# Matmuls of zeros by TensorE in the waits of an eight-layer transformer kernel

## The chip, the cores and the metric

The kernel runs on the eight cores of one Trainium2 chip: two dies, cores 0 to 3 and cores 4 to 7. Each core has a matrix engine (TensorE, PE in the rows), VectorE (DVE), ScalarE (ACT), GpSimd (POOL) and the DMA queues that SyncE (SP) issues. The metric is the time of one execution in microseconds (us) on the slowest core; lower is better. A core's span is the time from its first instruction to its last.

## The reference

Two sequences of 1024 tokens with 128 features go through four transformer layers. Each layer is an attention and a feed-forward part, each with a layer norm ahead and a residual sum behind:

```python
x = x + _L0_attn_ref(_layernorm(x), ...)   # causal linear attention, gated keys
x = x + _L0_ffn_ref(_layernorm(x), ...)    # both products on values rounded to 4-bit blocks of 16
x = x + _L1_attn_ref(_layernorm(x), ...)   # 8 heads of 64, a norm of its own behind
x = x + _L1_ffn_ref(_layernorm(x), ...)    # 15 experts, top 3, and a shared one
x = x + _L2_attn_ref(_layernorm(x), ...)   # 16 heads of 8, key blocks dropped by a threshold
x = x + _L2_ffn_ref(_layernorm(x), ...)    # ternary weights
x = x + _L3_attn_ref(_layernorm(x), ...)   # 16 heads of 8, rotary, causal
x = x + _L3_ffn_ref(_layernorm(x), ...)    # 8 experts, top 2
```

Nothing of this uses the values that the change computes.

## The kernel before

Four cores share one sequence and run the same program. Nearly all of it is computed by each of the four; the causal attention and the last experts take a quarter of the tokens per core (the tiles `x_own`, `x_norm_t_own`). There is no exchange between cores.

A core goes through the layers one block at a time. A block (`nc.Block()`) holds one function per engine, and the next begins when all engines have ended theirs, so the slowest engine of each block sets its end. The stages in order, with the lines at which the profile shows them:

- `layer_norm` (L179 to L257), nine times. VectorE takes the moments of the eight 128-token tiles (L179, L183), ScalarE the root (L240), VectorE the inverse in six small steps, then VectorE and ScalarE normalise (L208, L246). Where the next stage wants the features on the partitions (`transpose=True`, seven times), TensorE turns the tiles, four and four (L273), into banks 0 and 1, and ScalarE copies each bank out (L255, L257). The last such norm has only two tiles. Where it doesn't (`transpose=False`, ahead of the fp4 stage and behind the wide attention), TensorE does nothing.
- `linear_attention`, whose first work on TensorE is the projection L709; `fp4_mlp`; `wide_attention`, first projection L997; `add_normed` (three VectorE operations, L1323 to L1327).
- `route`: TensorE multiplies the gate weights (the logits, L308), VectorE and ScalarE then pick the experts (up to L344) while TensorE has nothing to do. Twice.
- `gated_experts`: TensorE first turns the expert weights of the tokens (L393), then per expert six products (L52 to L54), bias products for the first two chunks (L402), and the second layer (L414). ScalarE's gate (L453) is one instruction per expert and chunk. Twice, at 512 and at 256 columns.
- `blocked_prepare` and `blocked_attention`, whose last quad of heads ends in a chain of small steps on the five engines, each waiting for the one ahead; `ternary_mlp`; `rotated_prepare` (L1689, L1704); `causal_attention`.

In `fp4_mlp`, VectorE rounds values in twelve steps, each counted on the semaphore `step`. `tail(g)` on TensorE waits for all twelve, turns `fp_h` (L1465), ScalarE copies the turned tiles out (L1516), and TensorE multiplies them with the down weights (L1472).

In `blocked_attention`, the loop `after_steps()` walks what is left of the last quad. Its items are, in this order on TensorE: `counts` (L2657), the last values, `expand` (L2611), `sel` (L2628), `lsum` (L2601), `lq` (L2651), `counts`, `turn` (L2664), `expand`, `sel`, `turn`, `over` (L2669), `project` (L2673), `over`, `project`. `values(item)` and `ring(item)` first claim a PSUM bank (a wait until the bank's last reader is done) and then wait for the item's input.

## Time and profile before

| | |
|---|---|
| median of 3 runs | 937.41 us (934.77 to 937.66) |
| the profiled execution | 942.42 us |
| its span, slowest core (4) | 940.6 us |
| spans of the eight cores | 923.8 to 940.6 us |
| mean granted TensorE clock, by core | 0.835 to 0.850 |
| TensorE busy on core 4 | 720.8 us, 77% |
| VectorE, ScalarE, GpSimd busy | 619.0, 479.1, 110.9 us |

### The profile page before, as it was taken

What the parts mean: (1) busy time and instruction counts of PE and PEld (TensorE: products, weight loads), DVE (VectorE), ACT (ScalarE), POOL (GpSimd) and SP (SyncE); (2) the same over time, 40 slices, a digit from 0 to 9 for tenths busy, and PEclk for the clock granted to TensorE, in tenths of its full rate; (3) what the DMA queues carried; (4) which work ended last, traced back from release to release, by engine and by line L of the source; (5) the groups of instructions that cost most, each with busy time, mean ns of one, the idle gap of its engine ahead of it and who ended that gap; (6) DMA issues with size and microseconds to landing.
All of it is one profiled execution on the core that took longest, in us unless ns stands there. A gap on an engine that the chain in (4) does not pass through costs nothing. (4 is left out here: it accounts for less than half of the span.)

```text
span 940.6 us, 18057 instructions; the slowest of 8 cores (923.8 to 940.6 us)
## 1 busy us (share of the span) xinstructions
PE 720.8 (77%) x7182; PEld 448.2 (48%) x7188; DVE 619.0 (66%) x1275; ACT 479.1 (51%) x879; POOL 110.9 (12%) x164
## 2 busy tenths in 40 slices
PE   5746577799999972999762589899997856757858
PEld 2623534555555542788640134454443544622438
DVE  4879664566666656798853898777882137248637
ACT  3455353566666632232261289787888613132642
POOL 0000010011111100322020010201102003000013
PEclk9857688699999995699975599999999966577979
DMA  2000010000000004000047100000000002036000
GB/s 66 1 1 1 22 42 1 2 1 1 1 2 2 1 1 145 1 1 1 9 136 183 36 1 1 2 3 2 3 2 2 3 14 80 20 110 193 2 2 7
DMA packets 21009, 25.95 MB, mean 28 GB/s; under 512 B 3243, under 2 KB 16573, under 8 KB 20798
## 3 DMA queue, kind: packets, MB, share of 16 engines
q1 hardware_dynamic: 20926, 24.79, 9.2%
q8 instruction: 58, 0.95, 0.4%
q14 instruction: 25, 0.20, 0.1%
HBM read 18.76 MB, written 5.24 MB: 26 GB/s over the span
## 5 line engine op out<-in xcount | busy, mean ns | idle before, releaser
L2858 DVE TENSOR_REDUCE blm_tops<-psum 128x16 f32<-128x1024 f32 x128 | 150.5, 1218 | 29.5 <-PE psum L2551 29.0
L2708 ACT ACTIVATE blm_e<-psum 128x512 f32<-128x512 f32 x256 | 136.2, 618 | 6.6 <-PE psum L2575 4.9
L1177 ACT ACTIVATE wide_e<-psum,wide_minus_top 128x1024 f32<-128x1024 f32 x64 | 71.7, 1120 | 58.3 <-DVE wide_minus_top L1263 58.3
L1263 DVE TENSOR_REDUCE wide_minus_top<-psum 128x1 f32<-128x1024 f32 x64 | 75.4, 1220 | 23.2 <-PE psum L1035 23.2
L1268 DVE COPY wide_et<-psum 128x512 f32<-128x512 f32 x64 | 44.2, 691 | 46.5 <-PE psum L1053 46.5
L2551 PE MATMUL psum<-blk_k_stack,blk_q_stack 64*128 64x512 bf16 x256 | 55.1, 427 | 25.3 <-DMA blk_k_stack<-rows_blk 12.9
L2590 PE MATMUL psum<-blm_e,blk_v 128*32 128x256 f32 x1024 | 70.8, 395 | 0.3 <-ACT blm_e L2708 0.3
L2575 PE MATMUL psum<-blk_q_stack,blk_k_stack 64*128 64x256 bf16 x512 | 56.7, 285 | 16.8 <-ACT blk_ut L2727 11.1
L1053 PEld LDWEIGHTS psum<-identity,wide_e 64*128 64x128 f32 x1024 | 42.8, 147 | 32.0 <-issue 29.8
L1071 PE MATMUL psum<-wide_et,wide_v 128*64 128x512 f32 x224 | 55.3, 614 | 0.4
L273 PE MATMUL psum<-identity,x_norm 128*128 128x128 f32 x50 | 14.8, 449 | 51.4 <-DVE x_norm L208 51.4
L453 ACT ACTIVATE moe_gated<-psum,moe_w 128x512 f32<-128x512 f32 x34 | 23.4, 689 | 57.3 <-PE psum L54 57.3
L46 POOL TENSOR_TENSOR moe_w_part<-moe_w,moe_w_part 128x256 fp32r<-128x256 f32 x33 | 23.9, 728 | 220.9 <-DVE moe_w_part L41 220.9
L1053 PE MATMUL psum<-identity,wide_e 64*128 64x64 f32 x1024 | 49.5, 237 | 0.2
L2575 PEld LDWEIGHTS psum<-blk_q_stack,blk_k_stack 64*128 64x128 bf16 x512 | 19.3, 96 | 63.6 <-ACT blm_e L2708 33.1
L1035 PE MATMUL psum<-wide_k_high,wide_q_high 64*128 64x512 f32 x128 | 36.1, 527 | 14.9 <-ACT wide_e L1177 11.2
L414 PE MATMUL psum<-moe_w,moe_prod 128*128 128x128 f32 x336 | 46.5, 280 | 0.7 <-issue 0.4
L414 PEld LDWEIGHTS psum<-moe_w,moe_prod 128*128 128x128 f32 x336 | 45.1, 196 | 3.7 <-issue 1.0
L52 PE MATMUL psum<-moe_x_part,moe_w_part 128*128 128x512 f32 (+1 forms) x100 | 42.6, 426 | 4.6 <-DVE moe_w_part L41 4.3
L2727 ACT COPY blk_ut<-psum 128x512 f32<-128x512 f32 x64 | 38.7, 605 | 13.4 <-PE psum L2590 12.8
L1182 ACT COPY wide_et<-psum 128x512 f32<-128x512 f32 x64 | 37.6, 588 | 10.3 <-PE psum L1053 9.5
L2590 PEld LDWEIGHTS psum<-blm_e,blk_v 128*32 128x32 f32 x1024 | 27.2, 111 | 29.0 <-ACT blm_e L2708 12.0
(400 smaller groups left out, 1496.2 us busy)
## 6 DMA issues: line engine op xcount, KB each, us to landing
moe_w<-in_l1f_weights_dram SPq DMA_DIRECT2D x4, 774.0 KB, 8.9
moe_w<-in_l3f_weights_dram SPq DMA_DIRECT2D x4, 768.0 KB, 7.8
rows_blk<-blk_ut SPq DMA_DIRECT2D x4, 384.0 KB, 3.0
blk_l2a_consts<-in_l2a_consts_dram SPq DMA_DIRECT2D x1, 1089.0 KB, 5.0
rows_blk<-blk_ut SPq DMA_DIRECT2D x4, 256.0 KB, 3.2
blk_q_stack<-rows_blk SPq DMA_DIRECT2D x8, 128.0 KB, 2.8
blk_k_stack<-rows_blk SPq DMA_DIRECT2D x8, 128.0 KB, 2.8
rot_k_stack<-rows_rot SPq DMA_DIRECT2D x8, 128.0 KB, 2.9
```

Source lines behind the costliest of these rows:

```text
L52: pe.matmul(out, left_high, right_high, start=True, stop=False)
L414: mm = pe.matmul(y_ps[n % 2][:, j * P:(j + 1) * P], prod[n % (lag + 1)][:, j * P:(j + 1) * P], w[:, e, 2 * P:3 * P], start=True, stop=True)
L1053: mm = pe.transpose(turn_ps[j][:, k * dh:(k + 1) * dh], e[h][rows, k // TPC ^ swap, at:at + P], c.ident[rows, dh * j:dh * j + dh])
L1071: mm = pe.matmul(u_ps[dh * h:dh * h + dh, :], v[:, b * TPB + k, at:at + dh], et[half % 2][:, h, k, :], start=(k == 0), stop=(k == TPB - 1))
L1177: act.activation(e[h][:, :, :], score_ps(T, h), ACT.Exp, bias=minus_top[:, T, h:h + 1], accum_out=l[:, T, h:h + 1]).then_inc(exp_ready, 1)
L1263: dve.tensor_reduce(minus_top[:, T, h:h + 1], score_ps(T, h), AX.XY, ALU.max, negate=True).then_inc(top_ready, 1)
L1268: dve.tensor_copy(turned_to(T, h, 0), by_key_tile(turn_ps[0])).then_inc(et_dve, 1)
L2551: mm = pe.matmul(out[:, h, :], q_stack[rows_of(h), gp, t * P:(t + 1) * P], k_stack[rows_of(h), gp, lo:lo + BANK], start=True, stop=True)
L2575: mm = pe.matmul(out[h][:, at:at + 2 * P], k_stack[rows_of(h), gp, keys], q_stack[rows_of(h), gp, q], start=True, stop=inside)
L2590: mm = pe.matmul(av_ps[32 * j:32 * j + 32, h * 2 * P:(h + 1) * 2 * P], v_window(n, 2 * p + h, 4 * half + j), e[(16 * n + part) % 3][:, h, ...
L2708: act.activation(out, shared("exp", n, x, h), ACT.Exp, scale=SCALE).then_inc(exp_done, 1)
L2858: dve.tensor_reduce(tops[n % 2][:, 2 * p:2 * p + 2, t, lo // BLK:(lo + BANK) // BLK], src.rearrange("p h (b j) -> p h b j", j=BLK), AX.X, ...
```

## The change

A helper issues matmuls of a bfloat16 tile of zeros, 128x128 stationary and 128x512 moving, into a PSUM bank that nobody reads before it is written anew. It is called in six kinds of places: eight ahead of the turns in a transposing norm and four behind them; twelve in a norm that doesn't transpose; eight in `add_normed`; ten behind the routing logits; in the fp4 stage's last `tail`, three behind each of the steps 4 to 11 of VectorE's twelve, 24 in all; and in the last quad of the blocked attention, two ahead of each item but `av`, between the claim of the bank and the wait for the input, 28 in all. Together 188 matmuls per core. VectorE clears the tile of zeros in the first block, where it waits for the identity's DMA.

```diff
+        self.zeros = self.sbuf(ctx, "zeros", [P, BANK], BF16)
...
+def hold_clock(pe, c, out, count):
+
+    for _ in range(count):
+        pe.matmul(out, c.zeros[:, 0:P], c.zeros[:, :], start=True, stop=True)
...
+            dve.memset(c.zeros[:, :], 0.0)
...
+        if not transpose:
+            @block.tensor
+            def _(pe):
+                hold_clock(pe, c, c.bank(7), 12)
+
         if transpose:
             @block.tensor
             def _(pe):
+                hold_clock(pe, c, c.bank(7), 8)
                 for t in range(tiles):
...
                     pe.transpose(c.bank(t // TPC)[:, (t % TPC) * P:(t % TPC + 1) * P], dst[:, t, :],
                                  c.ident[:, :]).then_inc(turned, 1)
+                hold_clock(pe, c, c.bank(7), 4)
...
+            hold_clock(pe, c, c.bank(7), 10)
...
+        @block.tensor
+        def _(pe):
+            hold_clock(pe, c, c.bank(7), 8)
...
+                if g == CHUNKS - 1:
+                    for k in range(4, FP4_STEPS):
+                        pe.wait_ge(step, (of_h + g) * FP4_STEPS + k)
+                        hold_clock(pe, c, c.bank(4), 3)
                 pe.wait_ge(step, (of_h + g + 1) * FP4_STEPS)
...
-            def values(item):
+            def values(item, idle=0):
                 av_ps, = claim_shared(item)
+                hold_clock(pe, c, av_ps, idle)
...
-            def ring(item):
+            def ring(item, idle=0):
                 out = claim(*item)
+                hold_clock(pe, c, out[:, 0, :], idle)
...
-                    values(item)
+                    values(item, 0 if item[0] == "av" else 2)
                 else:
-                    ring(item)
+                    ring(item, 2)
```

TensorE's instructions from the end of the fp4 stage through the norm ahead of the wide attention, in the changed kernel (L1489 and L1496 are its numbers for L1465 and L1472, L287 for L273; x24 counts instructions of one form in a row, and the branch is the end of a block):

```order
L1496 MATMUL psum<-fp_down,fp_ht 128x128 x12
L111 MATMUL psum<-zeros 128x512 x24
L1489 MATMUL psum<-identity,fp_h 128x128 x8
L1489 MATMUL psum<-identity,fp_h 96x128 x4
L1496 MATMUL psum<-fp_down,fp_ht 128x128 x12
L1422 UNCONDITIONAL_BRANCH
L279 UNCONDITIONAL_BRANCH
L111 MATMUL psum<-zeros 128x512 x8
L287 MATMUL psum<-identity,x_norm 128x128 x8
L111 MATMUL psum<-zeros 128x512 x4
L161 UNCONDITIONAL_BRANCH
```

Before, the turns of `fp_h` followed the first L1472 directly, and the norm's block held the eight turns alone.

TensorE's instructions in the last part of the blocked attention, in the kernel before:

```order
L2651 MATMUL psum<-blk_l2a_tables,x_norm_t 128x4 x4
L2657 MATMUL psum<-blk_hot,blm_big 64x2 x4
L2659 MATMUL psum<-blm_big_own,blk_hot 128x16
L2664 MATMUL psum<-identity,x_norm_t 128x128 x4
L2611 MATMUL psum<-blm_keep,blk_hot 128x8 x8
L2628 MATMUL psum<-blk_ut,blm_sel 8x64 x64
```

And the same items in the changed kernel:

```order
L2677 MATMUL psum<-blk_l2a_tables,x_norm_t 128x4 x4
L111 MATMUL psum<-zeros 128x512 x2
L2683 MATMUL psum<-blk_hot,blm_big 64x2 x4
L2685 MATMUL psum<-blm_big_own,blk_hot 128x16
L111 MATMUL psum<-zeros 128x512 x2
L2690 MATMUL psum<-identity,x_norm_t 128x128 x4
L111 MATMUL psum<-zeros 128x512 x2
L2635 MATMUL psum<-blm_keep,blk_hot 128x8 x8
L111 MATMUL psum<-zeros 128x512 x2
L2652 MATMUL psum<-blk_ut,blm_sel 8x64 x64
```

A pair of zeros stands ahead of each item; where two items followed each other without a wait, as `turn` and `expand` here, the pair now stands between them.

## Rows read from the trace of the kernel before

**Rows 1.** Page, parts 1 and 2: busy share; granted clock in 40 slices.
```profile
PE 720.8 (77%) x7182; PEld 448.2 (48%) x7188; DVE 619.0 (66%) x1275; ACT 479.1 (51%) x879; POOL 110.9 (12%) x164
...
PEclk9857688699999995699975599999999966577979
```

**Rows 2.** Spans and mean granted clock of two cores.
```profile
core 1: 932.3 us, clock 0.842
...
core 4: 940.6 us, clock 0.835
```

**Rows 3.** Busy time by stretch, core 4: window and length, engines, PEclk, DMA.
```profile
14.10:20.20 6.10, 6.09 (x7) 2.50 (x8) 3.50 (x10) 2.57 (x3) 0.00 (x0) 1.00 0.13 53
20.20:24.30 4.10, 4.04 (x10) 1.52 (x8) 1.37 (x4) 3.09 (x6) 0.00 (x0) 1.00 0.00 0
...
122.30:126.00 3.70, 3.66 (x5) 1.61 (x6) 2.65 (x2) 0.00 (x0) 2.57 (x1) 0.50 0.01 2
...
368.00:371.70 3.70, 3.56 (x16) 3.48 (x16) 0.19 (x1) 1.28 (x1) 0.00 (x0) 0.50 1.05 385
378.20:392.20 14.00, 13.95 (x42) 10.88 (x43) 9.39 (x17) 3.71 (x5) 6.24 (x8) 0.50 0.00 1
392.20:405.00 12.80, 12.80 (x78) 11.35 (x78) 11.13 (x34) 3.84 (x6) 3.15 (x4) 1.00 0.00 0
...
758.80:772.80 14.00, 10.68 (x156) 9.20 (x156) 3.11 (x7) 0.59 (x1) 0.25 (x1) 0.50 0.01 2
819.40:825.70 6.30, 6.26 (x20) 4.74 (x21) 0.00 (x0) 0.37 (x1) 0.00 (x0) 0.50 0.00 0
```

**Rows 4.** Timeline: start, length, instructions; pairs of a 128x512 bfloat16 matmul.
```profile
853.25 1.03 PE L1949 MATMUL psum<-cau_mask,identity_bf 128*128 128x512 bf16 x2
...
883.12 0.60 PE L1949 MATMUL psum<-cau_mask,identity_bf 128*128 128x512 bf16 x2
```

**Rows 5.** Timeline of the norm ahead of the wide attention.
```profile
114.38 0.87 DVE L179 BATCH_NORM_STATS2 ln_stats<-x_res 128x6 f32<-128x128 f32 x4 [0.32 <-PEq L1402]
...
117.82 1.18 PE L273 MATMUL psum<-identity,x_norm 128*128 128x128 f32 x4 [4.49 <-DVE x_norm L208]
...
119.52 1.17 PE L273 MATMUL psum<-identity,x_norm 128*128 128x128 f32 x4 [0.52 <-DVE x_norm L208]
...
120.73 0.60 ACT L255 ACTIVATE x_norm_t<-psum 128x512 f32<-128x512 f32 x1 [0.51 <-PE psum L273]
...
122.34 15.79 PE L997 MATMUL psum<-x_norm_t,wide_l1a_wqk 128*128 128x512 f32 x32 [1.65 <-PEq L153]
```

**Rows 6.** Timeline of the fp4 stage's end.
```profile
98.94 1.62 DVE L1367 SCALAR_TENSOR_TENSOR fp_low<-fp_high,fp_low 128x1408 f32<-128x1408 f32 x1
...
105.06 2.82 PE L1465 MATMUL psum<-identity,fp_h 128*128 128x128 f32 x12 [5.90 <-DVE fp_h L1380]
...
108.64 4.69 PE L1472 MATMUL psum<-fp_down,fp_ht 128*128 128x128 f32 x24 [0.76 <-ACT fp_ht L1516]
```

**Rows 7.** Timeline: the first experts' block begins behind the routing.
```profile
376.08 1.87 PE L393 MATMUL psum<-identity,moe_comb 128*16 128x128 f32 x8 [4.47 <-PEq L287]
```

**Rows 8.** The gate L453: durations, first and last start; core 1, core 4.
```profile
L453 ACT ACTIVATE moe_gated<-psum,moe_w x34: 687/688/692, 379.9 to 454.4; 128x512 f32<-128x512 f32 x34
...
L453 ACT ACTIVATE moe_gated<-psum,moe_w x34: 687/689/692, 381.3 to 461.3; 128x512 f32<-128x512 f32 x34
```

**Rows 9.** Timeline: the selection L2628 twice in the last quad.
```profile
748.37 1.97 PE L2628 MATMUL psum<-blk_ut,blm_sel 128*8 128x64 f32 x128 [1.31 <-issue]
...
758.86 2.54 PE L2628 MATMUL psum<-blk_ut,blm_sel 128*8 128x64 f32 x88 [1.33 <-issue]
```

**Rows 10.** Timeline of the last norm, routing and first VectorE work behind.
```profile
905.30 0.49 DVE L179 BATCH_NORM_STATS2 ln_stats<-x_own 128x6 f32<-128x128 f32 x2 [0.30 <-PEq L1838]
...
908.35 0.73 PE L273 MATMUL psum<-identity,x_norm 128*128 128x128 f32 x2 [3.81 <-DVE x_norm L208]
...
913.35 0.29 DVE L41 CAST moe_w_part<-moe_w 128x256 fp32r<-128x256 f32 x1 [0.30 <-PEq L287]
```

## Prediction

> **What bounds the kernel now.** I read the page first. TensorE is busy 77% of the span, more than any other engine, yet no engine is busy all the time: the bound changes from stage to stage [rows 1]. The line of the granted clock shows where TensorE runs below its full clock: most slices from the start to the wide attention, a stretch in the middle, and the last fifth [rows 1]. Core 4 was granted 0.835 of the clock and is the slowest at 940.6 us, core 1 took 932.3 [rows 2].
>
> Then I read stretch by stage, to see what TensorE does where the clock is low [rows 3]. Three kinds stand out. In the first, a stage's projection begins right behind a norm, at the lower level, and runs there for some us: from 14.1 to 20.2 us seven records of L709 took 6.09 us (0.87 each), and from 20.2 on ten took 4.04 (0.40 each), so the clock is the whole difference; L997 ran low for 3.7 us, and L1689 with the first of L1704 for 6.3 us. In the second, the first experts run low for 14 us with TensorE busy in 13.95 of them. The third is small steps in a chain: the logits, 3.56 us, and the last 14 us of the blocked attention. In all of these TensorE is what the others wait for, so the clock is worth time. It isn't in the early blocked attention, where VectorE's maxima set the pace.
>
> What one zero costs can be read from an instruction of the same shape: two L1949 took 1.03 us at the lower level and 0.60 at the upper one [rows 4]. A pair holds one issue distance and one pipeline, and 512 columns at 1.2 and 2.4 GHz are 0.43 and 0.21 us. So eight zeros take 3.4 or 1.7 us, four 1.7 or 0.85.
>
> **The change part by part.**
>
> Projections behind norms. In the norm ahead of the wide attention TensorE waits from 114.4 to the first turn at 117.82, 3.4 us [rows 5]. Eight zeros fill just that, even at the lower level. Then come turns, a gap of 0.5 us, turns, and four more zeros to the block's end. So TensorE works nearly without a pause for some 7 us ahead of L997, where before only the turns stood. L709, worked without a pause from its first record, had the full clock after 6.1 us, and L997 after 3.7 [rows 3]. I expect the clock to be up when the projection begins, in most norms and cores. The gain is half the low time where TensorE is the pace: L709 3.0, L997 1.8, the rotary stage 2.2 of 3.1 (VectorE takes turns with it), and for the blocked stage's projection 0.7, an estimate from a third of L997's. Sum 7.7 us.
>
> The Trainium skill speaks against this step. Its page "TensorE: Matmul & The Clock Gate" (section "Part 4: PE-mode transpose") says that turns in transpose mode don't count as work for the clock. By that rule the clock would fall again between the eight and the four zeros. No row here shows a stretch of turns alone at the upper level, so I keep it as a rival below.
>
> Price at the norm's end. The last turn ends near 120.7 and ScalarE's copy at 121.33 [rows 5]. Four zeros at the upper level end at 121.6, some 0.2 us past the copy; at the lower level at 122.4, 1.1 us past it. Seven norms: 1.4 us or 7.7 us. I take 1.0, as the wide attention's block waited for its weights until 122.3 anyway. The other places cost nothing. A norm without turns hides twelve zeros (5.1 us low) behind the same moments and inverses, which took from 114.4 to past 119.5 [rows 5]. `add_normed` hides eight (3.4 us) behind three VectorE passes over 1024 columns, by L1367's 1.62 us for 1408 [rows 6] some 1.2 us each.
>
> The fp4 stage. TensorE waits 5.90 us ahead of the second L1465 [rows 6]. When it comes to the zeros at 99 us, VectorE has counted step 7, so twelve zeros go at once and then three per step of 0.9 to 1.6 us; at the upper level the last ends near 104.1, a us ahead of L1465. Then L1465 (2.82) and L1472 (4.69) run at the upper level: 2.3 us saved on L1472 and, since three ScalarE copies pace the turns, 0.4 on L1465. Sum 2.7. The bounds are 0 (the clock falls anyway) and 3.7 (half of both). At the lower level 24 zeros are 10.3 us, 4 us too many; L1472 just ahead has the clock up by then, so I don't take that.
>
> Routing. The logits take 3.56 us [rows 3]; at the upper level half, 1.8 saved. Ten zeros behind them take 4.3 us low or 2.1 high against the 4.2 us that VectorE needs until the block ends ahead of 376.08 [rows 7], so 0.3 lost at worst. Net 1.2.
>
> The first experts. L393 follows 0.5 us behind the zeros, then L52. On core 1 the gates ran from 379.9 to 454.4, 74.5 us; on core 4, low until 392.2, from 381.3 to 461.3, 80.0 us [rows 8]. Same work, so 5.5 us is what the low clock costs this core. With TensorE at work all through the routing the clock should be up for the experts: 5.5 us here, 0 to 1 on a core like core 1.
>
> The last quad. L2628 took 1.97 us for 128 at the upper level; 758.86 on it took 2.54 for 88 [rows 9], so the rest of the 14.0 us [rows 3], of which 10.7 are TensorE's, would lose up to 5.6 at the upper level. But a pair of zeros stands on the chain wherever two items follow each other without a wait: ahead of both `expand`, of `lsum`, `turn` and both `over`, six pairs or twelve zeros, 2.6 us high and 5.1 low. The pairs alone don't keep TensorE busy from 753 to 758 us, so I expect the clock to fall now and then. Between 3.0 gained and 0.5 lost: 1.8.
>
> The last norm and routing. Only 3.05 us lie between the norm's start and its first turn, and little work behind it [rows 10]. Eight zeros delay the turn by 0.4 us, four add up to 1.8 to the block if low, and ten zeros behind short logits need 4.3 of some 2.4 us if low. If the clock rises in the eight, it costs 0.5 and gives back as much in the logits and the experts. Net 0; bounds -3.5 and +1.
>
> Sum for core 4: 7.7 - 1.0 + 2.7 + 1.2 + 5.5 + 1.8 + 0 = 17.9 us, from the profiled 942.4 to 924.5. That execution lies 5.0 us above the median of 937.4, and core 4's 5.5 in the experts is what most cores don't pay. A core at 936 without that term saves 12.4 and ends at 924 too. So **925 us**.
>
> **The rivals.**
>
> *The clock falls in the turns.* Then each norm's zeros are spent ahead of the turns and the projection starts low, with four zeros at the lower level on the block's end. What is left: half of the projections' gain (3.9, as the four zeros still stand ahead of them), fp4 0.9, experts 5.5 on a core like 4, last quad 1.5, less 5 at the ends and 2 in the last routing: 4.8 us on core 4, and on a core without the 5.5 nothing or a loss of a us. The slowest core then stands between 933 and 937: **935**. For it: the page's rule. Against it: L393, which is such turns, stands ahead of the experts on core 1, whose 74.5 us show the clock up soon after.
>
> **How the numbers follow.** Forecast 0.66, turns 0.17, zeros don't count 0.10, hidden 0.07. What a measurement of this kernel can't tell from no change is within 0.3%, 934.6 to 940.2. Faster: 0.66, with 0.09 of the turns' case and 0.01 of the hidden one, 0.76. Same: 0.07 and 0.05 of these two, 0.12. Slower: 0.10, with 0.01 of each of them, 0.12. The forecast's own range: with every bound high (fp4 3.7, last quad 3.0, last norm 1.0, blocked projection 1.5, rotary 3.1, norm ends 0.3) it gains 5.6 us more, 919, and the three runs before lie 2.9 us apart, so 916. With every bound low (fp4 0, last quad -0.5, last norm -3.5, projections at two thirds) it gains 11 less, 936. With the turns' case whole and the hidden one in part it is 915 to 938.
>
> **What would show it.** Each step has its row: the granted clock above 0.9 on average against 0.84; zeros at 0.21 us each in most norms; L709 and L997 at 0.4 us per record from the first; block starts at most 0.3 us later behind a norm; L1472 near 2.4 us in the second tail; the logits near 1.8; the gates' first to last start near 74.5 us on every core; L2628 near 2 us twice. If the clock is up in the eight zeros and down in L997, the turns' rival holds. If zeros stand at 0.43 us everywhere, the slow one does. I'd be wrong too if the pairs in the last quad cost more than the clock gives there, which the length from L2651 to the last L2673 shows.

## The result and the profile after

The changed kernel takes 926.6 us (median of 4 runs, 921.5 to 928.7) where the kernel before, run beside it, takes 937.5. The ratio is 0.986, 95% interval 0.983 to 0.989: 11 us faster. Runs in which a die was disturbed are left out of every ratio and mean below.

The page of the changed kernel, its busy shares, the granted clock in 40 slices (answers to [rows 1]), the group of the zeros and its line of the gate:

```profile
PE 750.2 (81%) x7376; PEld 444.2 (48%) x7376; DVE 617.2 (67%) x1276; ACT 478.5 (52%) x879; POOL 110.3 (12%) x164
...
PEclk9867988799999997999975599999999997566999
...
L111 PE MATMUL psum<-zeros 128*128 128x512 bf16 x188 | 58.0, 451 | 19.0 <-PEq L116 6.1
```

TensorE is busy 29 us more, and the zeros are 58, so its real work takes 29 us less (another core is shown, but they run the same program). The clock rose from 0.6 to 0.9 in the fifth slice and from 0.5 and 0.6 to 0.7 and 0.9 in the sixteenth and seventeenth. The cores of the same execution (answers to [rows 2]):

```profile
core 1: 925.4 us, clock 0.886
core 2: 918.0 us, clock 0.892
...
core 4: 910.0 us, clock 0.902
```

The slowest core is now another, and which one it is changes from run to run. The spans of the eight cores average 933.3 us before and 917.8 after in the profiled executions. This mean is steadier than the slowest core, so I use it for stages: the table gives each stretch between the same two instructions in both kernels, mean over the cores, lowest and highest in brackets.

| stretch | before | after | forecast of the gain |
|---|---|---|---|
| linear attention, from L709 | 35.3 (33.9 to 36.7) | 33.0 (32.3 to 33.6) | 3.0 on core 4 |
| fp4 stage, first part | 15.5 | 14.7 | none |
| fp4 stage, the rest | 42.3 (42.0 to 42.6) | 39.0 (38.7 to 39.3) | 2.7 |
| L997 to the first L1053 | 32.7 (32.1 to 35.0) | 32.7 (31.1 to 34.4) | 1.8 |
| first routing, L308 to L52 | 10.2 | 9.8 (8.6 to 10.3) | 1.2 |
| first experts, to about the 100th record of L414 | 37.4 (35.1 to 41.0) | 36.4 (34.6 to 41.7) | 5.5 on core 4 |
| projections ahead of the blocked attention | 35.7 (35.4 to 36.6) | 33.3 (32.7 to 34.1) | 0.7 |
| blocked attention, main loop | 243.6 (243.2 to 244.1) | 244.9 (243.8 to 246.6) | none |
| last quad, from the last L2651 | 19.1 (18.2 to 20.0) | 15.0 (14.6 to 16.0) | 1.8 |
| rotary stage, L1689 to L1945 | 26.3 (25.8 to 27.0) | 24.4 (23.0 to 27.4) | 2.2 |
| last experts to the end | 24.9 | 24.0 | none |

With the norms, the ternary stage and the rest, which the table leaves out, the stretches give the mean's 15.5 us. The slowest core shows less, 11 us.

The timeline of core 4 from the first norm on (start, length, engine, line; L111 is a zero, L287 was L273, L725 was L709), then through the end of the fp4 stage and the wide attention's norm (L1489 was L1465, L1496 was L1472, L1013 was L997), and one window with its PEclk:

```profile
5.33 3.45 PE L111 MATMUL psum<-zeros 128*128 128x512 bf16 x8 [5.33 <-PEq L116]
8.78 0.92 PE L287 MATMUL psum<-identity,x_norm 128*128 128x128 f32 x4
10.48 0.84 PE L287 MATMUL psum<-identity,x_norm 128*128 128x128 f32 x4 [0.78 <-DVE x_norm L216]
11.16 1.03 PE L111 MATMUL psum<-zeros 128*128 128x512 bf16 x4
12.48 7.11 PE L725 MATMUL psum<-x_norm_t,lin_l0a_w 128*128 128x512 f32 x16 [0.30 <-PEq L161]
...
98.06 1.53 PE L1489 MATMUL psum<-identity,fp_h 128*128 128x128 f32 x12 [0.84 <-DVE fp_h L1400]
100.51 2.92 PE L1496 MATMUL psum<-fp_down,fp_ht 128*128 128x128 f32 x24 [0.92 <-ACT fp_ht L1540]
104.47 1.89 PE L111 MATMUL psum<-zeros 128*128 128x512 bf16 x8 [1.04 <-PEq L1422]
107.92 0.92 PE L287 MATMUL psum<-identity,x_norm 128*128 128x128 f32 x4 [1.56 <-DVE x_norm L216]
```
```profile
12.48:19.60 7.12, 7.11 (x16) 2.93 (x16) 5.14 (x14) 5.49 (x7) 0.00 (x0) 1.00 0.00 1
```

Read the first norm thus: eight zeros in 3.45 us are at the lower level (0.43 us from start to start), the turns behind them take 0.92 and not 1.17 to 1.18 [rows 5], four zeros in 1.03 us are at the upper level, and the projection does 16 records in 7.11 us, 0.44 each from the first on, where it did seven at 0.87 [rows 3]. The fp4 end: L1465's 2.82 became 1.53, L1472's 4.69 became 2.92 [rows 6]. At 104.47 a norm is entered with the clock up. Then eight zeros last 1.89 us of the wait of 3.4 us, and TensorE idles 1.56. The same count lasts 3.45 us at one level and 1.89 at the other, so it covers the wait only where it is slow.

The projection L997 (now L1013) on the same core, and the VectorE work beside it in the kernel before:

```profile
112.19 1.96 PE L1013 MATMUL psum<-x_norm_t,wide_l1a_wqk 128*128 128x512 f32 x4 [0.86 <-PEq L161]
114.89 12.28 PE L1013 MATMUL psum<-x_norm_t,wide_l1a_wqk 128*128 128x512 f32 x28 [0.76 <-DVE wide_l1a_bqk L1293]
```
```profile
122.68 2.31 DVE L1277 TENSOR_SCALAR wide_l1a_bqk<-wide_l1a_bqk 128x4 f32<-128x4 f32 x1
```

It begins at the upper level, 0.43 us per record. But the fifth record needs the biases that VectorE prepares from the block's start on (L1277 before, L1293 now), and these are ready 2.7 us into the block whatever the clock is. Before, the fifth record began at 3.5 us, now at 2.7, on all eight cores. So the low time is gone and gives 0.8 us, not 1.8. The table says 0.0, as the clock falls more often further on. Behind the projection TensorE waits 2.5 us for VectorE, and around that wait the clock falls on four cores (one before). It falls again toward the end of the stretch on six cores, as before, but earlier: the bias products took 1.21 us on core 4 and take 1.83 now.

The gate on core 1, core 4 and core 2 (answers to [rows 8]):

```profile
L469 ACT ACTIVATE moe_gated<-psum,moe_w x34: 687/688/692, 374.8 to 449.3; 128x512 f32<-128x512 f32 x34
...
L469 ACT ACTIVATE moe_gated<-psum,moe_w x34: 687/688/691, 368.2 to 442.8; 128x512 f32<-128x512 f32 x34
...
L469 ACT ACTIVATE moe_gated<-psum,moe_w x34: 687/688/693, 366.4 to 447.3; 128x512 f32<-128x512 f32 x34
```

Core 4 went from 80.0 to 74.6 us, as forecast. Core 2, like core 6, stands at 80.9. Its routing and first products on TensorE (L323 was L308, L409 was L393):

```profile
354.85 1.93 PE L323 MATMUL psum<-moe_l1f_gate,x_norm_t 128*128 128x15 f32 x16 [0.30 <-PEq L161]
356.62 2.32 PE L111 MATMUL psum<-zeros 128*128 128x512 bf16 x10
361.25 1.15 PE L409 MATMUL psum<-identity,moe_comb 128*16 128x128 f32 x8 [2.31 <-PEq L302]
363.44 0.77 PE L52 MATMUL psum<-moe_x_part,moe_w_part 128*128 128x512 f32 x1 [1.05 <-POOL moe_w_part L46]
364.01 0.63 PE L53 MATMUL psum<-moe_x_part,moe_w_part 128*128 128x512 f32 x1
```

Here the logits were at the upper level (1.93 against 3.56 in [rows 3]), the ten zeros took 2.3 us of the wait, TensorE idled 2.31 us, and the experts began low (0.63 for an L53 that takes 0.39 at the upper level). They stayed low for 15.7 us with TensorE busy. On the other six cores the logits began low (on core 7 the clock fell within them), the zeros were low (core 1: ten in 3.93 us), and the experts began high.

The last quad on core 4: L2690 was L2664, L2652 was L2628, L2699 was L2673.

```profile
736.39 0.60 PE L2690 MATMUL psum<-identity,x_norm_t 128*128 128x128 f32 x4
736.83 0.59 PE L111 MATMUL psum<-zeros 128*128 128x512 bf16 x2
737.36 0.35 PE L2635 MATMUL psum<-blm_keep,blk_hot 64*128 64x8 bf16 x8
737.64 0.61 PE L111 MATMUL psum<-zeros 128*128 128x512 bf16 x2
738.74 1.97 PE L2652 MATMUL psum<-blk_ut,blm_sel 128*8 128x64 f32 x128 [0.49 <-DVE blm_sel L2950]
...
743.72 1.16 PE L2699 MATMUL psum<-blk_l2a_w_out,x_norm_t 128*128 128x128 f32 x8 [0.35 <-DVE x_norm_t L2976]
```

The clock holds to the end of it. In the kernel before, core 1 had this (continues the pattern of [rows 9]):

```profile
751.40 2.53 PE L2628 MATMUL psum<-blk_ut,blm_sel 128*8 128x64 f32 x88 [1.32 <-issue]
754.64 1.25 PE L2628 MATMUL psum<-blk_ut,blm_sel 128*8 128x64 f32 x40 [0.71 <-issue]
...
759.49 2.04 PE L2673 MATMUL psum<-blk_l2a_w_out,x_norm_t 128*128 128x128 f32 x8 [0.87 <-DVE x_norm_t L2950]
```

There is a pause of 0.71 us ahead of the 89th matmul that no semaphore explains ("issue"). It stands at the 89th on all eight cores, 0.7 to 1.25 us long. In the changed kernel it is gone from there. The clock record puts the fall of the clock 0.4 to 4.6 us ahead of this run's first matmul, so the pause did not cause it; on six of the eight cores it stays low to the end of the quad. A like pause, 1.05 to 1.41 us on seven cores, now stands in the main loop, which became 1.2 us longer:

```profile
719.28 0.52 PE L2652 MATMUL psum<-blk_ut,blm_sel 128*8 128x64 f32 x24
720.87 0.41 PE L2652 MATMUL psum<-blk_ut,blm_sel 128*8 128x64 f32 x16 [1.06 <-issue]
```

### The profile page after: what moved, and what is told of

Its sections match the earlier page's. It is cut to its first block and busy times, and to the rows that moved or that the text cites. A ratio compares the mean times of both kernels' runs of the same rounds, so it can differ in the third digit from the quotient of the medians.

```text
span 925.4 us, 18428 instructions; the slowest of 8 cores (910.0 to 925.4 us)
## 1 busy us (share of the span) xinstructions
PE 750.2 (81%) x7376; PEld 444.2 (48%) x7376; DVE 617.2 (67%) x1276; ACT 478.5 (52%) x879; POOL 110.3 (12%) x164
## 5 line engine op out<-in xcount | busy, mean ns | idle before, releaser
L2884 DVE TENSOR_REDUCE blm_tops<-psum 128x16 f32<-128x1024 f32 x128 | 150.3, 1216 | 31.1 <-PE psum L2575 30.7
L111 PE MATMUL psum<-zeros 128*128 128x512 bf16 x188 | 58.0, 451 | 19.0 <-PEq L116 6.1
L1069 PEld LDWEIGHTS psum<-identity,wide_e 64*128 64x128 f32 x1024 | 42.4, 146 | 32.1 <-issue 30.2
L2599 PEld LDWEIGHTS psum<-blk_q_stack,blk_k_stack 64*128 64x128 bf16 x512 | 19.3, 96 | 63.1 <-ACT blm_e L2734 32.3
L1051 PE MATMUL psum<-wide_k_high,wide_q_high 64*128 64x512 f32 x128 | 36.3, 531 | 15.0 <-ACT wide_e L1193 11.2
L2753 ACT COPY blk_ut<-psum 128x512 f32<-128x512 f32 x64 | 38.7, 604 | 14.0 <-PE psum L2614 13.6
L52 PE MATMUL psum<-moe_x_part,moe_w_part 128*128 128x512 f32 (+1 forms) x100 | 40.0, 400 | 3.8 <-DVE moe_w_part L41 2.0
## 6 DMA issues: line engine op xcount, KB each, us to landing
moe_w<-in_l1f_weights_dram SPq DMA_DIRECT2D x4, 774.0 KB, 10.2
```

The source lines that it names most:

```text
L111: pe.matmul(out, c.zeros[:, 0:P], c.zeros[:, :], start=True, stop=True)
L1069: mm = pe.transpose(turn_ps[j][:, k * dh:(k + 1) * dh], e[h][rows, k // TPC ^ swap, at:at + P], c.ident[rows, dh * j:dh * j + dh])
L2599: mm = pe.matmul(out[h][:, at:at + 2 * P], k_stack[rows_of(h), gp, keys], q_stack[rows_of(h), gp, q], start=True, stop=inside)
L2884: dve.tensor_reduce(tops[n % 2][:, 2 * p:2 * p + 2, t, lo // BLK:(lo + BANK) // BLK], src.rearrange("p h (b j) -> p h b j", j=BLK), AX.X, ...
```

## The experiments

Twelve kernels, in three sets; each set ran on one chip with the kernel before beside it. The theory to test: **streaming by TensorE in its waits lifts the clock**. Rivals: that only an occupied queue matters, that turns don't count, that values count, and for the last quad that the zeros did something other than lift the clock. "Mean of spans" is over the eight cores and the compared runs.

| kernel | ratio to before (95%) | mean of spans | mean clock |
|---|---|---|---|
| before, three sets | | 933.1, 932.7, 931.5 | 0.848 to 0.850 |
| thin | 0.998 (0.995 to 1.000) | 932.0 | 0.851 |
| turned_zeros | 0.982 (0.978 to 0.985) | 918.0 | 0.894 |
| norms_only | 0.987 (0.984 to 0.990) | 921.8 | 0.876 |
| rest_only | 0.991 (0.988 to 0.995) | 929.1 | 0.866 |
| shift_only | 0.997 (0.994 to 1.000) | 930.4 | 0.849 |
| tail_waits | 0.986 (0.981 to 0.991) | 919.8 | 0.890 |
| norm_ahead | 0.981 (0.974 to 0.987) | 918.5 | 0.890 |
| route_long | 0.986 (0.981 to 0.991) | 919.5 | 0.896 |
| control | 0.991 (0.988 to 0.994) | 920.3 | 0.891 |
| aligned | 0.984 (0.980 to 0.987) | 916.2 | 0.897 |
| mixed | 0.989 (0.983 to 0.995) | 917.0 | 0.893 |
| nonzero | 0.987 (0.983 to 0.991) | 919.3 | 0.894 |

**The columns, not the instructions (thin).**

```diff
-        pe.matmul(out, c.zeros[:, 0:P], c.zeros[:, :], start=True, stop=True)
+        pe.matmul(out[:, 0:8], c.zeros[:, 0:P], c.zeros[:, 0:8], start=True, stop=True)
```

> Each of the 188 matmuls of zeros streams 8 columns and not 512; number, place and order stay. If it is TensorE's streaming that lifts the clock, the gain is gone: mean granted clock near 0.845 as in the kernel before, 937 us (935 to 940), the gates' first to last start 80 us on some cores and 74.5 on others as before, the last tail of the fp4 stage with the turns at 2.8 us. If it were enough that TensorE's queue always has an instruction, the clock would stay near 0.89 and the time would be 925 to 927 us or less, since the zeros cost nothing then.

The clock is back at 0.851 and the gain is gone but for 1.1 us of the mean. Core 1 has its first norm and projection as before the change:

```profile
10.53 1.17 PE L287 MATMUL psum<-identity,x_norm 128*128 128x128 f32 x4 [0.53 <-DVE x_norm L216]
11.50 0.29 PE L111 MATMUL psum<-zeros 128*128 128x8 bf16 x4
12.81 9.66 PE L725 MATMUL psum<-x_norm_t,lin_l0a_w 128*128 128x512 f32 x15 [1.02 <-PEq L161]
```

One thing was not expected: the last quad took 15.2 us, like the changed kernel, and the main loop 244.9. So the last quad's gain did not need the 512 columns. Core 2, where the clock rises within the run of L2652 and stays up (0.66 us for the turns behind it):

```profile
751.04 3.34 PE L2652 MATMUL psum<-blk_ut,blm_sel 128*8 128x64 f32 x128 [1.06 <-DVE blm_sel L2950]
755.09 0.66 PE L2690 MATMUL psum<-identity,x_norm_t 128*128 128x128 f32 x4 [0.58 <-ACT x_norm_t L2762]
```

That led to shift_only.

**Turns in place of zeros (turned_zeros).** This is the rival of the turns, tried directly.

```diff
-        pe.matmul(out, c.zeros[:, 0:P], c.zeros[:, :], start=True, stop=True)
+        for q in range(4):
+            pe.transpose(out.bitcast(BF16)[:, q * P:(q + 1) * P], c.zeros[:, q * P:(q + 1) * P], c.ident_bf[:, :])
```

> Each matmul of zeros is replaced by four turns (transposes) of the same zeros, 128 columns each, so the same columns are streamed in transpose mode. If turns count for the clock like any other work, the time stays at 926 us (923 to 930) with the mean granted clock near 0.89. If turns don't count, which is what the page 'TensorE: Matmul & The Clock Gate' of the Trainium skill says in its part on transpose mode, the clock is back near 0.845 and the zeros' time is paid for nothing: 937 us and up to 15 us more.

The gain is all there. Core 1 did nothing but turns up to its first projection, and that runs at the upper level from its first record:

```profile
7.05 3.57 PE L112 MATMUL psum<-identity_bf,zeros 128*128 128x128 bf16 x32 [7.05 <-PEq L117]
10.49 0.93 PE L288 MATMUL psum<-identity,x_norm 128*128 128x128 f32 x4
12.19 0.84 PE L288 MATMUL psum<-identity,x_norm 128*128 128x128 f32 x4 [0.77 <-DVE x_norm L217]
12.87 1.06 PE L112 MATMUL psum<-identity_bf,zeros 128*128 128x128 bf16 x16
14.22 7.11 PE L726 MATMUL psum<-x_norm_t,lin_l0a_w 128*128 128x512 f32 x16 [0.30 <-PEq L162]
```

The rival is dead for this kernel. The Trainium skill, page "TensorE: Matmul & The Clock Gate", section "Part 4: PE-mode transpose", has it that work in transpose mode doesn't count as busy in the same way and that the full clock doesn't engage for it. These rows say that it does, at 0.894 of mean clock with turns alone in all 188 places.

**Two halves (norms_only, rest_only).** One kernel keeps the zeros of the norms and `add_normed`, the other those of the fp4 end, the routings and the last quad (the `hold_clock` calls of the other half are deleted).

> The zeros stay in the norms and in add_normed alone (16 of a step's places), those of the fp4 end, the routing and the last quad are gone. If each place acts by itself, this keeps what the stages behind the norms gained on the cores' mean: 2.4 us in the linear attention, 2.5 ahead of the blocked attention, 2.0 in the rotary stage, less 0.5 at norm ends, so 930 to 933 us and a clock near 0.87; the fp4 end, the experts and the last quad read as before. If the places need each other (the clock carried from one to the next), the stages behind the norms gain less too and the time is 935 or more.

> The zeros stay in the fp4 end, behind the routing logits and in the last quad; the norms and add_normed have none. If each place acts by itself: 3 us of the fp4 end, 3 of the last quad and 1 to 5 of the experts on a core stay, so 929 to 932 us and a clock near 0.865, with the linear, blocked and rotary projections at the low level as before. If most of the gain came from the norms, as my sum had it in its largest term, it is 933 or more.

Against their set's 933.1 the means fell by 11.3 and 4.0 us, together 15.3; turned_zeros, with all places, fell by 15.1 in the same set. The totals agree, but the stages do not add up, so this is no proof that each place acts by itself:

| stretch, mean of the cores | before | norms_only | rest_only | all places (changed kernel) |
|---|---|---|---|---|
| L997 to the first L1053 | 32.7 | 32.7 | 34.5 | 32.7 |
| first experts | 37.4 | 37.7 | 34.7 | 36.4 |
| last quad | 19.1 | 16.7 | 15.0 | 15.0 |

The last quad, which has no zeros in norms_only, shrank there too (the next experiment), so its gain is in both halves. Against that, with the routing's zeros but none in the norms all eight cores begin the logits low and all eight are quick in the experts; zeros in the norms made the logits quick on some cores and lost the experts there. And rest_only lost 1.8 us at L997. Without the 2.4 us of the last quad the norms gave 9 us of the 15. My sum had 6.7 behind the norms net of their ends, and 11.2 elsewhere on core 4.

**Where instructions lie in the stream (shift_only).** The kernel before, plus this in the norms that don't turn (matmuls of 8 columns here):

```diff
+        if not transpose:
+            @block.tensor
+            def _(pe):
+                hold_clock(pe, c, c.bank(7), 40)
```

> The kernel before, with no zeros in any of the changed places: only 40 matmuls of 8 columns of zeros in each of the two norms that don't turn, where TensorE is idle, so that all later instructions of TensorE stand 80 matmuls further on in its stream. In the kernel before, the second L2628 of the last quad is broken at its 89th matmul by a pause of 0.7 to 1.25 us on all eight cores, and the clock is low from there on; in the kernel with 8-column zeros the pause stands elsewhere and the last quad takes 15.2 us (cores' mean) against 19.1. If the pause hangs on where the instructions lie in the stream, this kernel has no pause there and its last quad takes 16 to 17.5 us, with nothing else changed: 2 us less, 0.998 of the time before. If the pairs of zeros in the last quad were what removed it, the last quad takes 19.1 us as before and the pause stays at the 89th.

The pause is gone on all eight cores and the last quad takes 17.1 us:

```profile
745.34 3.60 PE L2641 MATMUL psum<-blk_ut,blm_sel 128*8 128x64 f32 x128 [1.32 <-issue]
749.73 1.09 PE L2679 MATMUL psum<-identity,x_norm_t 128*128 128x128 f32 x4 [0.79 <-ACT x_norm_t L2751]
```

All 128 matmuls (L2628 before) run in one piece: the run takes 3.0 to 3.3 us where it took 4.2 to 4.7. On this core the clock is still low behind them (1.09 for the turns), as on two others; on five it rises within the run, and on four of these it falls again before the quad ends. So 2.0 of the 4.1 us that the changed kernel gained in the last quad come with any instructions put in upstream. Of the rest, thin has 1.9, with 28 matmuls of 8 columns in the quad's chain, and the full length adds 0.2; norms_only, with long zeros elsewhere and none in the quad, stays at 16.7. In thin the clock rose 2.6 to 5.3 us behind the run's start on all eight cores and stayed up for 7 to 10 us. How so short matmuls do that no run here shows. The pause in its new place costs 1.2 us of it again. The whole kernel got 3 us faster (0.997; the interval reaches 1.000).

**The other pause (aligned, control).** The changed kernel with 94 matmuls of 8 columns in `tail(g)` ahead of its wait, and the changed kernel again as it is:

```diff
+                if g == 0:
+                    tick(pe, c, c.bank(4), 94)
```

> The changed kernel with 94 matmuls of 8 columns in the first tail of the fp4 stage, where TensorE waits, and nothing else, so that from there on TensorE's instructions lie 94 matmuls further on. In the changed kernel the blocked attention has a pause of 1.05 to 1.4 us inside the 753rd record of L2652, and its main loop takes 244.9 us where that of the kernel before took 243.6; with 80 or (four turns each) 456 added matmuls ahead of it there was no such pause and 243.7 to 243.9. If the pause goes by the place in the stream with a period of 128 matmuls, it is gone here and the loop takes 243.5 to 244.0, 1 us less in the time. If not, 244.9.

> The changed kernel once more, to have its time and its profile on the chip of the other three: 926 us, ratio 0.986 to 0.988, main loop of the blocked attention 244.9, the experts at 34.7 on most cores and at 41.7 where the logits were at the upper level.

No core has the pause at that place any more. On core 1, the same end of a run of L2652 (now L2660):

```profile
716.81 0.91 PE L2660 MATMUL psum<-blk_ut,blm_sel 128*8 128x64 f32 x52
717.65 0.39 PE L2607 MATMUL psum<-blk_q_stack,blk_k_stack 64*128 64x256 bf16 x4
```

The main loop takes 244.5 us, not the 243.5 to 244.0 that I expected, against 245.4 of the control in the same set: 0.9 less. Of the thirteen kernels with added matmuls, five have no such pause in the loop (norms_only, shift_only, turned_zeros, mixed, aligned), and their loops take 243.7 to 244.5; in the eight others it stands on five to eight cores, and the loops take 244.4 to 245.7. In time, aligned is 7 us below the control (923 against 930; means of spans 916.2 and 920.3). Only 0.9 of it is the loop's; 1.2 is the blocked projection, which aligned doesn't touch and where the control's cores scatter from 32.8 to 36.6. The rest is spread over many stages in which the two kernels' cores differ by chance or by a cause that I can't name. The control is the changed kernel: its ratio was 0.986 in the first measurement and 0.991 here, which shows how far one kernel's ratio moves between sets. None of the control's cores had quick logits, so it says nothing on its second expectation, the 41.7 us behind them.

**Long zeros in the routing (route_long).** Sixteen behind the logits for ten, and ahead of the first expert product:

```diff
+            hold_clock(pe, c, c.bank(4), 4)
```

> The changed kernel with sixteen zeros behind the routing logits, not ten, and four more ahead of the first expert product in both expert stages. In the changed kernel ten zeros at the upper level last 2.1 us of a wait of 4.3 us, and on the two cores where that was so the experts then began low and took 41.7 us to the 100th record of L430 against 34.7 on the other six. If the zeros' own halving is the cause, all eight cores are at 34.7 here and the cores with quick logits save 7 us; where the logits are slow the sixteen cost up to 1.5 us in the routing. The mean of the spans falls 1 us, the slowest core's little: 925 to 927. If the cause is another (the turns L409 or the wait behind them), some cores still show 41.7.

All eight cores stand at 34.7 us, none at 41.7. But here only one core had quick logits, and the control has all eight at 34.7 with nothing changed, so this run alone says little. Over the profiled executions it is clearer. With ten fillers behind them, quick logits came on ten cores of five kernels: six took 41.7 us or so in the experts (two in the changed kernel, two in turned_zeros, one each in tail_waits and aligned), and four 35.2 to 36.1 (three of nonzero, one of aligned), where the clock came back sooner. With the longer fillers of route_long and mixed they came on six cores, and none lost anything. So the quick zeros leave a wait in which the clock can be lost, and filling it helps. They are not the only way to lose it: core 2 of norm_ahead took 40.8 us behind slow logits. The price came too: the routing takes 11.0 us in place of 9.8 (10.3 in the control), and on all eight cores the stretch from the last norm to the last experts takes 10.8 us or more, where it was 9.5 on six. Core 1, entered low:

```profile
357.02 5.78 PE L111 MATMUL psum<-zeros 128*128 128x512 bf16 x16
363.10 1.03 PE L409 MATMUL psum<-identity,moe_comb 128*16 128x128 f32 x8 [0.30 <-PEq L302]
363.97 1.03 PE L111 MATMUL psum<-zeros 128*128 128x512 bf16 x4
365.26 0.47 PE L52 MATMUL psum<-moe_x_part,moe_w_part 128*128 128x512 f32 x1 [0.27 <-issue]
```

**All twelve ahead of the turns (norm_ahead).**

> The changed kernel with the twelve zeros of an eight-tile norm all ahead of the turns and none behind them. In the changed kernel eight zeros at the upper level last 1.9 us of a wait of 3.4 us, and four behind the turns cost the block 1.2 us where the clock is low (8.3 against 7.1). If it is the wait ahead of the turns that loses the clock, the logits and L1013 start at the upper level on more cores (logits near 1.9 us on 5 or more of 8 against 2 of 8) and no norm ends at 8.3; the rotary and blocked stages stay at 24 and 33 us; total 1 to 3 us less, 924. If the four behind the turns are what carries the clock into the projection, the stages behind the norms are 1 to 2 us longer each and the time is 930 or more. Where a norm begins low, twelve zeros last up to 5.1 us and the turns come up to 1.7 us later.

Both branches held, in different stages. No norm ahead of the rotary stage takes 8.3 us any more (7.2 mean, 7.7 before the edit), and the stage behind takes 23.6 against 24.4. But L1013 got worse, 34.2 against 32.7, the projections ahead of the blocked attention took 34.0 against 33.3, and the logits did not start high on more cores. The row of core 1 tells why, and the two below it are of the changed kernel, the last of eight loads on SyncE's queue and its time to landing:

```profile
115.38 15.79 PE L1013 MATMUL psum<-x_norm_t,wide_l1a_wqk 128*128 128x512 f32 x31 [3.18 <-PEq L161]
```
```profile
108.80 0.44 SPq L3020 DMA_DIRECT2D wide_l1a_shift<-in_l1a_shift_dram  x1
...
wide_l1a_shift<-in_l1a_shift_dram SPq DMA_DIRECT2D x1, 64.0 KB, 5.9
```

TensorE idles 3.18 us ahead of it. The block can't end before its weights are there: in the changed kernel that load lands at 114.7 us, whatever the norm does, and L1013 starts at 115.1 there. Without zeros behind the turns the clock fell on all eight cores 2.3 to 0 us ahead of L1013, which then ran low for its first 3.0 to 6.1 us and took 15.79 us on this core, as long as on core 4 before the change [rows 5]. With four zeros behind the turns none of the eight was low at its start, though TensorE idled as much as 2.65 us behind the zeros, and on one the clock fell 1.2 us later. So here the four behind the turns carry the clock over the wait for the weights. What L1013 gains by it is capped at 0.8 us by VectorE's biases, as shown above. The ratio 0.981 overlaps that of the changed kernel.

**Pairs only where TensorE waits (tail_waits).**

```diff
-                    values(item, 0 if item[0] == "av" else 2)
+                    values(item, 2 if item[0] == "sel" else 0)
...
-                    ring(item, 2)
+                    ring(item, 2 if item[0] in ("counts", "lq", "project") else 0)
```

> The changed kernel with the pairs of zeros in the last quad only ahead of sel, lq, counts and project, where TensorE waits anyway; none ahead of expand, lsum, turn and over. If a pair on the chain costs its 0.43 us and the clock holds without it, the stretch from the last L2651 to the norm is 1.0 to 2.0 us shorter than the changed kernel's 15.0 (mean over the cores), and the time 925 us. If those pairs are what holds the clock up, it falls in the stretch and that takes 15 to 18 us; the time is then 927 to 929.

Neither alone. The stretch shrinks by 0.6 us (14.4), as 0.4 per pair saved is partly paid back by a clock that now falls in it on seven of eight cores (three in the changed kernel), and the ternary norm behind, up to the stage's first long products, grows by 1.05 (13.9 against 12.8). The pairs on the chain give about what they cost. The ratio stays at 0.986.

**Values (nonzero).**

```diff
-            dve.memset(c.zeros[:, :], 0.0)
+            dve.memset(c.zeros[:, 0:BANK:2], 1.5)
+            dve.memset(c.zeros[:, 1:BANK:2], -2.75)
```

> The changed kernel with the tile filled with 1.5 and -2.75 in turn by columns in place of zeros, so that every product is non-zero and the sums change with each column. If the clock goes by TensorE's activity and not by values, nothing changes: 926 us, mean granted clock 0.89. If values count, the clock rises sooner (more than 0.90, below 924 us) or, if the chip holds back on power, falls (below 0.88, above 929 us).

The clock is 0.894 against the control's 0.891, and the mean of spans is within 1 us of it: values make no difference that shows.

**The repairs together (mixed).**

```diff
+            if tiles > 4:
+                pe.wait_ge(step, 5 + 2 * tiles)
+                hold_clock(pe, c, c.bank(7), 4)
...
+            hold_clock(pe, c, c.bank(4), 4 if rows else 0)
...
+                ahead = name in ("ln_mlp2", "ln_rot")
+                hold_clock(pe, c, c.bank(7), 12 if ahead else 8)
...
+                hold_clock(pe, c, c.bank(7), 0 if ahead else 4)
...
+                    tick(pe, c, c.bank(4), 86)
```

> The changed kernel with four edits. First routing: ten zeros behind the logits, four more once VectorE has replaced the chosen logits, and four ahead of the first expert product. Then the two norms ahead of the ternary and the rotary stage have twelve zeros ahead of the turns and none behind. Last, 86 matmuls of 8 columns in the first tail of the fp4 stage, where TensorE waits, so that what follows lies 94 matmuls further on in TensorE's stream. If the halving of the zeros is what loses the first experts, they take 34.7 us on all eight cores, with the routing at most 0.5 us longer (10.2). If the twelve ahead are right for the rotary stage, no core pays 8.3 us in its norm and the stretch behind it is 23 to 24.5. If the place in the stream sets the pause in the blocked attention, the main loop is 1 us shorter than the changed kernel's 244.9. Sum 3 us: the mean of the spans 915, the median 923 to 924. If the changes of clock between cores only move about, 926.

In the stages the steps did what was expected: experts 34.7 on all eight cores, the routing 9.45 (9.8 in the changed kernel, 10.3 in the control; but five cores had quick logits here, against two and none), the rotary norm 7.0 and its stage 23.3 with no core above 23.7. The main loop gained half of the 1 us (244.4). The profiled mean is 915.2, over the compared runs 917.0, the slowest core's median 924. But the ratio's interval (0.983 to 0.995) holds the changed kernel's, so no gain of the whole is shown. Aligned, at 0.984 against the control's 0.991 on the same chip, is the one version whose interval lies apart from its control's, by a hair (0.987 and 0.988), and it overlaps the changed kernel's of the first measurement.

## Why the prediction was right, and where it wasn't

The forecast was 925 us, 926.6 was measured, and the mechanism is the one that it named: the clock is up when the projections begin, by the zeros' streaming (thin), not by values (nonzero), and turns count (turned_zeros). The rivals of the turns and of the zeros fell. The third, that another engine takes over as the pace, fell for the whole and held at L997.

That the number came so near is in good part luck. The sum was for core 4: 17.9 us, to 924.5. Core 4 saved 30.6 us (940.6 to 910.0), and the slowest core of the profiled execution was now core 1, which saved 6.9 (932.3 to 925.4). Of the signs, the mean clock reached 0.893 and not 0.9, L1472 2.92 us and not 2.4, the logits were quick on two cores of eight, and the gates missed 74.5 us on two; L709, L997 and L2628 read as forecast. Two readings were off, with no effect on the sum: ten records from 20.2 us on count one that straddles the window, so a record takes 0.44 us and not 0.40, and half of the last quad's 10.7 us is 5.3, not 5.6. By steps:

- **Projections behind norms.** Linear attention: 3.8 on core 4, 2.4 on the mean (3.0 forecast). Rotary 2.0 (2.2). Blocked 2.5 where I had 0.7, an estimate from a third of L997's low time; the low time ahead of that attention fell from 25 to 20 us, so it was mis-sized by 1.8.
- **L997: wrong.** 1.8 forecast, 0.0 on the mean. The projection did begin at the upper level, as the working said. The step that failed is "half the low time where TensorE is the pace": from the fifth record on it waits for the biases of VectorE's L1277, ready 2.7 us into the block, which leaves 0.8 us; and 0.8 were lost again further on in the stretch, where the clock now falls on more cores.
- **Norm ends.** 1.0 forecast; the six eight-tile norms with turns are together 1.2 longer on the mean.
- **fp4.** 3.3 for 2.7, since L1465 was not paced by ScalarE: it shrank by 1.3, not 0.4 (2.82 to 1.53), while L1472 gave 1.8 of 2.3. Another 0.8 in the first part, from the norm ahead, was not in the sum.
- **Routing and first experts.** On core 4 the sum held: 5.4 us in the gates. "The clock should be up for the experts" did not hold for every core, and the mean gained 1.0. I had priced the ten zeros at both levels, but only for what they cost, not for the wait that they leave uncovered when quick. Two cores fell into it and lost 7 us; the counts under route_long speak for that as the cause. The routing gave 0.4 on the mean, not 1.2, as the logits start low on five cores and fall to it on a sixth.
- **Last quad.** 4.1 for 1.8, but 2.0 by a cause that I had not seen: the row of 88 matmuls stood in front of me [rows 9], and I took it for the clock alone. Nearly all of the rest came with zeros of 8 columns too. Nor was the new pause in the main loop (1.2) foreseen.
- **Last norm and routing.** 0 forecast, with 1.0 given behind it in the last experts and 0.2 lost ahead.

So the sum came near partly by errors that cancel: L997 and the logits short by 2.6, the blocked projection, fp4 and last quad over by 5.5, the new pause and the two cores' experts against it. Why 15 us on the mean of the cores are 11 in the slowest one is not shown: it is set by whichever core lost the clock most often. In other sets the slowest core's median fell by 18.0 where the mean fell by 15.1 (turned_zeros), and by 15.8 where it fell by 15.3 (aligned).

What stays open: how near-empty matmuls hold the clock in the last quad, which wait of the instruction stream the pause is (it moves with 80 to 114 added matmuls, and 94 more removed it as a step of 128 would, which is one case), why some cores get the clock back in the experts at once and others after 14 to 16 us, and what aligned gains beyond the loop and the projection, 2 us on the mean.

## What to carry to other kernels

Filler work for the clock pays where TensorE's own long work stands right behind a wait and sets the pace, here some 9 of 15 us in the kernel with the norms' zeros alone. Where the stage also waits for another engine, the gain ends at that engine's work: at L997 VectorE's biases left 0.8 us of 1.8, so look for what else the first products need. A fixed count fits at one level only: tying part of the filler to the steps of the engine that is waited for, as mixed did, kept the experts quick, with slow logits in 10.7 to 10.8 us of routing, where the longer count of route_long took 10.8 to 11.7. When added instructions gain somewhere, run the same count with almost no columns: it shows what does not need the columns. A sum that agrees over two halves of a change is no proof that the parts are independent; compare stage by stage.

## What the runs showed of the hardware

Turns lift and hold the clock like other matmuls (mean granted clock 0.894 with turns alone as filler, 0.893 with zeros, 0.848 without), and non-zero values do no more than zeros (0.894 against 0.891). A 128x512 bfloat16 matmul of zeros starts every 0.43 us at the lower level and every 0.22 us at the upper. In two cores of the changed kernel TensorE was busy for 15.7 us in the experts' products without the clock rising. And a run of 128x64 matmuls is broken by a pause of 0.7 to 1.7 us at one and the same instruction on most or all of the cores, and which one it is moved with matmuls added far ahead of it in the program.
